# A three-layer graph network and an attention layer: the first graph's adjacency loaded in another order, its first layer multiplied group by group

### What is the reference?

```python
def _normalize_adj(adj):
    deg = jnp.sum(adj, axis=-1)
    dinv = jnp.power(deg + EPS, -0.5)
    return dinv[:, :, None] * adj * dinv[:, None, :]

def _gcn(x, adj_norm, W, b, act):
    z = jnp.einsum('bij,bjf->bif', adj_norm, x)
    z = jnp.einsum('bif,fo->bio', z, W) + b
    return act(z) if act is not None else z
...
    h = _gcn(x, adj_norm, W1, b1, jax.nn.relu) + x
    h = _gcn(h, adj_norm, W2, b2, jax.nn.relu) + h
    h = _gcn(h, adj_norm, W3, b3, None) + h
...
    # then attention over the same adj, on h
    h = jnp.einsum('bnd,ed->bne', x, W_w) + W_b
    e = jnp.einsum('bjl,bkl->bjk', h @ A, h)
    e = e + jnp.swapaxes(e, 1, 2)
    attention = softmax(jnp.where(adj > 0, e, NEG), axis=1) * adj
    h_prime = jax.nn.relu(jnp.einsum('bij,bjk->bik', attention, h))
    coeff = jnp.concatenate([x, h_prime], axis=-1) @ gate_w + gate_b
    return coeff * x + (1.0 - coeff) * h_prime
```

### What was edited?

Only the first graph's load and first layer are touched.

- The chunks come in the order 0, 4, 8, 12, 1, 5, 9, 13 and so on (`FIRST_ORDER`): four chunks together hold one group of 512 columns of every tile, the degrees of that group's nodes among them.
- A chunk is loaded by four DMAs of 128 partitions x 512 elements (before: 32 partitions x 4 x 512), all from SyncE's queue. The constants move to ScalarE's queue.
- Degrees, root and scaling run four times, for one group of nodes each.
- All 16 tiles of the first graph's first layer are multiplied in plain float32 by new code on TensorE, each product as soon as its column group and its tile's scaled `x` are there; the layer's `a_hi`, `a_lo` and `xs_lo` work is gone for this graph, and the counts of the semaphores are shifted for that.
- Every fourth chunk's row sums are all ScalarE's; they write to SBUF instead of PSUM.

```diff
+FIRST_ORDER = [q * G + g for g in range(G) for q in range(Q)]
+X_AT = (2, 6)
+WEIGHTS_K = 5
...
-        def load_first(eng, v, quadrants):
+        def load_first(sp, k):
...
-            rows = slice(v * FIRST_ROWS, (v + 1) * FIRST_ROWS)
-            for q in quadrants:
-                src = adj[0, rows, q * (N // Q):(q + 1) * (N // Q)].rearrange("(n c) j -> c n j", c=C)
-                eng.dma_start(first[v % NFIRST][q * C:(q + 1) * C], src).then_inc(s_first[v % NFIRST], 16)
+            row = FIRST_ORDER[k] * FIRST_ROWS
+            for n in range(FB):
+                src = adj[0, row + n * C:row + (n + 1) * C].rearrange("c (q j) -> q c j", q=Q)
+                sp.dma_start(first[k % NFIRST][:, n], src).then_inc(s_first[k % NFIRST], 16)
...
+        def first_root(act, g):
+            act.wait_ge(s_dsum0, g + 1)
+            part = slice(g * TG, (g + 1) * TG)
+            nc.scalar.activation(root[:, part], deg[:, part], ACT.Sqrt).then_inc(s_root0, 1)
+
+        def first_scaled(act, g):
+            act.wait_ge(s_x[g * TG // (T // 2)], 16 * Q)
+            act.wait_ge(s_dinv0, g + 1)
+            for t in range(g * TG, (g + 1) * TG):
+                nc.scalar.activation(xs_full[:, t], feat[:, t], ACT.Copy, scale=dinv[:, t:t + 1]).then_inc(s_xhi, 1)
...
         def tensor_layers(pe, b, end, more):
             for u in range(NU):
                 layer, since = UNITS[u][0], u % UL
+                if layer == 0 and not end:
+                    continue
...
         def _(sp):
+            for k in range(NFIRST_CHUNKS):
+                load_first(sp, k)
+                if k in X_AT:
+                    load_x(sp, 0, X_AT.index(k))
...
         def _(act):
+            act.dma_start(raw_ww[:], W_w).then_inc(s_const, 16)
...
+            for k in range(NFIRST_CHUNKS):
+                first_sums(act, k)
+                if k >= Q and k % Q == 0:
+                    first_root(act, k // Q - 1)
+                if k >= Q and k % Q == 1:
+                    first_scaled(act, k // Q - 1)
+            first_root(act, G - 1)
+            first_scaled(act, G - 1)
             graphs(act, scalar_layers, scalar_attention, scalar_end)
...
         def _(dve):
+            for k in range(NFIRST_CHUNKS):
+                turn_first(dve, k)
+                if k >= Q and k % Q == 0:
+                    first_degrees(dve, k // Q - 1)
+                    first_newton(dve, k // Q - 1)
...
+            def degree_sums(g):
+
+                pe.wait_ge(s_sum_act, Q * (g + 1))
+                pe.wait_ge(s_sum_dve, dve_sums(Q * g + Q - 1))
+                nc.tensor.matmul(bank(3)[:, g * T:(g + 1) * T], same_row[:], sums_of[:, g], start=True,
+                                 stop=True).then_inc(s_summed, 1)
+
+            def first_products(g, tiles_in):
+
+                for t in tiles_in:
+                    pe.wait_ge(s_xhi, t + 1)
+                    last = nc.tensor.matmul(ps_z[g], xs_full[:, t], natural(adj_t[:, t], g), start=t == 0,
+                                            stop=t == T - 1)
+                return last
+
+            def first_group(g):
+
+                pe.wait_ge(s_turned, TURNED_A_CHUNK * Q * (g + 1))
+                if g > 0:
+                    first_products(g, range(g * TG))
+                for i in range(g + 1):
+                    if i == G - 2:
+                        degree_sums(G - 1)
+                    first_products(i, range(g * TG, (g + 1) * TG))
...
+            degree_sums(0)
+            weights()
+            first_group(0)
+            degree_sums(1)
+            first_group(1)
+            degree_sums(2)
+            first_group(2)
+            pe.wait_ge(s_turned, NV)
             pe.wait_ge(s_swc, 2)
+            late = range(T - TG, T)
+            first_products(G - 1, range(T - TG))
+            first_products(0, late)
+            first_products(1, late).then_inc(s_unit, chunk_done(0, 0) + 1)
+            first_products(2, late)
+            weight_z(pe, 0, False, 0, 0)
+            first_products(3, late).then_inc(s_unit, UL - chunk_done(0, 0) - 1)
+            weight_z(pe, 0, False, 0, 1)
             graphs(pe, tensor_layers, tensor_attention, tensor_end)
```

More of the change, by code:

```diff
@@ L48, with dve_sums @@
 NFIRST = 6
-CONST_V, X_V, WEIGHTS_V = 2, 9, 9
-SP_QUADRANTS, ACT_QUADRANTS = (0, 1), (2, 3)
-ACT_AHEAD = NFIRST - 1
+FIRST_ORDER = [q * G + g for g in range(G) for q in range(Q)]
+X_AT = (2, 6)
+WEIGHTS_K = 5
+def dve_sums(k):
+    return sum(1 for i in range(k + 1) if i % Q != 0)
 RINGC = 3
@@ L87 @@
 SPLIT_PER_GRAPH = sum(SPLIT_UNIT)
+SKIPPED_UNITS = sum(SPLIT_UNIT[:UL])
+SKIPPED_TILES = T - len(NATIVE[0])
 def rank(u):
@@ L212, in gnn_kernel @@
         stage = [sb(f"stage{s}", [P, NB, P], F32, stage0 + s * NB * P * 4) for s in range(NSTG)]
+        pieces = [ring0 + s * N * 4 for s in range(RINGC)] + [stage0, place(N * 4)]
         first = [sb(f"first{i}", [P, FB, N // Q], F32, at)
-                 for i, at in enumerate([blk[1], blk[2], blk[3], ring0 + N * 4, ring0 + 2 * N * 4, stage0])]
-        pieces = [ring0 + s * N * 4 for s in range(RINGC)] + [stage0, place(N * 4)]
+                 for i, at in enumerate([blk[1], blk[3], ring0 + N * 4, ring0 + 2 * N * 4, stage0, pieces[-1]])]
         a_hi = [sb(f"a_hi{s}", [P, Q, 2 * P], F32R, at) for s, at in enumerate(pieces)]
@@ L226, in gnn_kernel @@
         row_sums = sb("row_sums", [P, N // C], F32, pair1)
+        summed_out = [deg_rows[2][:, 0:N // Q], deg_rows[2][:, N // Q:2 * (N // Q)], z_sb[0][:]]
         h_norm = [sb(f"h_norm{s}", [P, P], F32, place(P * 4)) for s in range(2)]
@@ L300, in gnn_kernel @@
         s_out = sem("s_out")
-        s_newton0 = sem("s_newton0")
+        s_newton0, s_dsum0, s_root0 = sem("s_newton0"), sem("s_dsum0"), sem("s_root0")
+        s_newton_first, s_dinv0 = sem("s_newton_first"), sem("s_dinv0")
         s_met_dve, s_met_sp = sem("s_met_dve"), sem("s_met_sp")
@@ L351, in gnn_kernel, with load_x @@
         OUT_INC = 16 * Q * len(OUT_PARTS)
-        def load_x(eng, b, half, quadrants=range(Q)):
+        def load_x(sp, b, half):
             t0, t1 = half * T // 2, (half + 1) * T // 2
-            for q in quadrants:
-                eng.dma_start(feat[q * C:(q + 1) * C, t0:t1], node_rows(x[b], q, t0, t1)).then_inc(s_x[half], 16)
+            for q in range(Q):
+                sp.dma_start(feat[q * C:(q + 1) * C, t0:t1], node_rows(x[b], q, t0, t1)).then_inc(s_x[half], 16)
         def load_rows(sp, b):
@@ L366, in load_rows @@
                              ).then_inc(s_rows[d % ROW_BUFS], 16)
-        def load_first(eng, v, quadrants):
[L370 to L373, removed]
-            rows = slice(v * FIRST_ROWS, (v + 1) * FIRST_ROWS)
-            for q in quadrants:
-                src = adj[0, rows, q * (N // Q):(q + 1) * (N // Q)].rearrange("(n c) j -> c n j", c=C)
-                eng.dma_start(first[v % NFIRST][q * C:(q + 1) * C], src).then_inc(s_first[v % NFIRST], 16)
+        def load_first(sp, k):
+            if k >= NFIRST:
+                sp.wait_ge(s_turned, TURNED_A_CHUNK * (k - NFIRST + 1))
+                sp.wait_ge(s_sum_act, k - NFIRST + 1)
+                sp.wait_ge(s_sum_dve, dve_sums(k - NFIRST))
+            row = FIRST_ORDER[k] * FIRST_ROWS
+            for n in range(FB):
+                src = adj[0, row + n * C:row + (n + 1) * C].rearrange("c (q j) -> q c j", q=Q)
+                sp.dma_start(first[k % NFIRST][:, n], src).then_inc(s_first[k % NFIRST], 16)
         def load_stage(sp, b, k, v):
@@ L439, in dinv_by_node @@
         def dinv_by_node(act, k, q):
-            act.wait_ge(s_newton, NEWTON * k + NEWTON)
+            act.wait_ge(s_newton, NEWTON * k)
             for s in range(TG):
@@ L449, in degree_root @@
         def degree_root(act, k):
-            act.wait_ge(s_dsum, k + 1)
+            act.wait_ge(s_dsum, k)
             nc.scalar.activation(root[:], deg[:], ACT.Sqrt).then_inc(s_root, 1)
@@ L457, in split_x @@
             if layer == 0 and t == 0:
-                act.wait_ge(s_dinv, b + 1)
+                act.wait_ge(s_dinv, b)
                 if end:
@@ L469, in wait_buffer @@
             layer, t, _ = UNITS[u]
+            if b == 0 and (before(u) is None or before(u) < UL):
+                eng.wait_ge(s_turned, NV)
+                eng.wait_ge(s_sum_act, NFIRST_CHUNKS)
+                eng.wait_ge(s_sum_dve, dve_sums(NFIRST_CHUNKS - 1))
+                eng.wait_ge(s_swc, 2)
             if before(u) is not None:
-                eng.wait_ge(s_unit, NU * b + before(u) + 1)
+                if b > 0 or before(u) >= UL:
+                    eng.wait_ge(s_unit, NU * b + before(u) + 1)
             elif BUFFER[u] < RINGC and end:
@@ L501, in scalar_layers @@
                 layer, since = UNITS[u][0], u % UL
-                if layer == 0:
+                if layer == 0 and end:
                     if since == 0:
@@ L509, in scalar_layers @@
                         split_x(act, b, end, 0, since - 1)
-                else:
```

(108 more changed lines are left out.)

### What did one profiled run look like?

How to read it: one execution, slowest core, us unless ns; L and a number is a source line. 1 busy time by engine, 2 the same in 40 slices (tenths; PEclk the granted TensorE clock), 3 DMA queues, 4 the chain that set the end, 5 groups by cost and what they waited for, 6 DMA issues and landing times.

```text
span 2282.0 us, 26053 instructions
## 1 busy us (share of the span) xinstructions
PE 2151.1 (94%) x8296; PEld 1449.8 (64%) x8296; DVE 1825.0 (80%) x2719; ACT 1593.2 (70%) x2495; POOL 591.1 (26%) x217
## 2 busy tenths in 40 slices
PE   0699999999999999999999999999999999999997
PEld 0477666766577755776657766677656766577754
DVE  5777879878898788987888878987779878898754
ACT  3687775877758777686757867587775877755474
POOL 0001460015500164011720127101470015500164
PEclk9999999999999999999999999999999999999999
DMA  9243476435845377453765428553475435830001
GB/s 263 88 147 123 108 168 153 160 130 130 174 129 174 105 159 172 136 176 97 162 148 161 161 76 194 128 185 123 106 168 152 159 129 131 176 81 1 35 14 43
DMA packets 357719, 303.81 MB, mean 133 GB/s; under 512 B 25680, under 2 KB 316624, under 8 KB 357584
## 3 DMA queue, kind: packets, MB, share of 16 engines
q1 hardware_dynamic: 334608, 285.37, 46.7%
q10 hardware_dynamic: 22976, 16.79, 3.0%
HBM read 276.89 MB, written 25.17 MB: 132 GB/s over the span
## 4 chain that ended last, share of the span: by engine, by line
PE 79%; DVE 14%; DMA 2%; issue 2%; POOL 1%; ACT 1%; SPq 1%; DVEq 0%; POOLq 0%; ACTq 0%
PE ps_z L992 17%; PE ps_z L880 14%; PE ps_z L887 10%; PE ps_z L889 10%; PE ps_z L891 9%; PE ps_e L976 4%; PE ps_e L978 4%; PE ps_e L980 4%; DVE a_lo L683 4%; DVE ps_e L703 2%; PE ps_e L902 2%; DMA first<-in_adj_dram 2%; DVE prob L814 2%; DVE feat L707 1%; PE ps_z L951 1%
## 5 line engine op out<-in xcount | busy, mean ns | idle before, releaser
L683 DVE TENSOR_TENSOR a_lo<-adj_t,a_hi 128x1024 fp32r<-128x1024 f32 x560 | 679.9, 1234 | 103.9 <-ACT a_hi L480 101.0
L480 ACT ACTIVATE a_hi<-adj_t 128x1024 fp32r<-128x1024 f32 x496 | 514.5, 1052 | 177.3 <-PE ps_z L891 176.1
L1026 POOL TENSOR_TENSOR prob<-prob,adj_t 128x2048 f32<-128x2048 f32 (+1 forms) x128 | 478.9, 3742 | 257.6 <-ACT prob L590 257.6
L992 PE MATMUL ps_z<-prob,h_norm 128*128 128x512 f32 x1024 | 459.6, 593 | 11.6 <-issue 10.4
L887 PE MATMUL ps_z<-a_hi,xs_lo 128*128 128x512 f32 x1120 | 411.3, 448 | 17.1 <-ACT gathered L496 8.4
L880 PE MATMUL ps_z<-adj_t,xs_full 128*128 128x512 f32 x832 | 381.6, 592 | 0.0
L889 PE MATMUL ps_z<-a_hi,xs_hi 128*128 128x512 f32 x1120 | 349.0, 393 | 0.0
L1015 POOL TENSOR_TENSOR feat<-feat,bias 128x512 f32<-128x512 f32 x32 | 66.5, 2077 | 1081.0 <-DVE xs_lo L668 1081.0
L891 PE MATMUL ps_z<-a_lo,xs_hi 128*128 128x512 f32 x1120 | 345.8, 390 | 0.0
L992 PEld LDWEIGHTS ps_z<-prob,h_norm 128*128 128x128 f32 x1024 | 192.9, 189 | 215.5 <-issue 206.1
L630 DVE STREAM_TRANSPOSE adj_t<-stage 128x1024 f32<-128x1024 f32 x224 | 269.5, 1228 | 20.1 <-POOL prob L1026 13.7
(11 more groups left out here) (88 smaller groups left out, 2139.2 us busy)
## 6 DMA issues: line engine op xcount, KB each, us to landing
deg_rows<-in_adj_dram SPq DMA_DIRECT2D x224, 512.0 KB, 4.5
stage<-in_adj_dram SPq DMA_DIRECT2D x896, 128.0 KB, 3.3
first<-in_adj_dram SPq DMA_DIRECT2D x32, 256.0 KB, 14.9
first<-in_adj_dram ACTq DMA_DIRECT2D x32, 256.0 KB, 13.0
x_dram<-feat SPq DMA_DIRECT2D x32, 256.0 KB, 2.4
feat<-in_x_dram SPq DMA_DIRECT2D x60, 128.0 KB, 3.8
h_dram<-h_rows SPq DMA_DIRECT2D x40, 192.0 KB, 2.2
h_in<-h_dram ACTq DMA_DIRECT2D x120, 64.0 KB, 3.3
```

The costliest lines, as they stand in the source:

```text
L480: nc.scalar.activation(a_hi[BUFFER[u]][:], half_columns(t, h), ACT.Copy).then_inc(s_hi_act, 1)
L683: nc.vector.tensor_tensor(a_lo[BUFFER[u]][:], half_columns(t, h), a_hi[BUFFER[u]][:].bitcast(F32), ALU.subtract).then_inc(s_lo, 1)
L992: last = nc.tensor.matmul(ps_z[g], h_norm[t % 2][:], natural(prob[t % RINGC][:], g), start=t == 0, stop=t == T - 1)
L1026: nc.gpsimd.tensor_tensor(r, r, adj_t[:, t, cols], ALU.mult).then_inc(s_prob, 1)
```

### What were the times without the change?

| | |
|---|---|
| time, median of 3 | 2284.97 us (2284.93 to 2286.39) |
| the profiled execution's own time | 2283.87 us |
| its span in the profile | 2282.0 us |
| PE busy | 2151.1 us (94%) |
| VectorE (DVE) busy | 1825.0 us (80%) |
| ScalarE (ACT) busy | 1593.2 us (70%) |
| GpSimd (POOL) busy | 591.1 us (26%) |
| granted TensorE clock, mean | 0.997 |
| PE busy in 10 us stretches, 0:10 to 70:80 | 0, 0, 0.69, 0, 0, 1.01, 0, 2.02 us |
| PE busy in 80:90 and after | 10.00 of 10 us |

### What happened to the run time?

Slower: a run takes 3.7% more time than it did.

The changed kernel takes 2368.74 us, median of 5 (2368.16 to 2369.77), against 2285.78 us before (median of 5): 1.0366 times as long, 95% interval 1.0353 to 1.0379. That is 83 us more, where 32 us less were forecast.

A forecast was written before the change was run, and what follows sets the result against it. Load, then TensorE, bounds the first 124 us: 65 us turned load + 24 products + 1 reaches the weights at 90 instead of 123.67, with perhaps 2 for slow products. 32 us saved gives 2253 us, range 2243 to 2268.

The forecast's parts named there:

- I estimate 300 for one queue over all partitions.: First graph's load: one queue over all partitions carries 300 GB/s, so about 18 MB need 60 us.
- All transposed at 65 us, with VectorE's work fitting under the load.: First load's transposes: VectorE's about 45 us and perhaps 10 more fit under the load; all is turned at about 65 us.
- 28 products, 24 us, stand behind the load.: TensorE in layer 1: four products of group 2, twelve of group 3 and twelve late ones remain, 24 us.
- Two microseconds for products that start slowly.: TensorE after an idle stretch: products run at about half pace, 0.85 us for a pair, which may cost 2 us.
- The way in which it ends slower: First load: one queue carries only 170 GB/s, the load ends at 108 us, time 2296 us; chance of slower 0.04.

### Why was the prediction wrong?

The prediction had the change save 32 us: the first adjacency would be loaded and transposed at 65 us, with 25 us of TensorE work left behind it. The measured change costs 83 us, and the main cause is one thing: the new chunk DMAs read a source pattern of 4 x 32 x 512, whose slowest (first) dimension is 4, and only four of the 16 DMA engines work on such a DMA. The load ran at 101 GB/s, with packets on 0.26 of the engines' time (the DMA share), where it had run at up to 347 GB/s with a share of 1.06. With the source pattern alone altered so that its slowest dimension is 128, the same kernel took 2253.86 us; with the whole shape of the old DMAs (32) put back 2276.21 us; with 2 instead of 4, 2532.51 us at a share of 0.13. And the new shape alone in the kernel before, from two queues, took 2391.18 us.

The Trainium skill states this on the page "DMA: Bandwidth & Descriptors", in the section "Why a DMA increments its semaphore by 16 and not by 1": the engines of a DMA number the largest k up to 16 that divides the slowest dimension, other than 1, of source and of destination. The runs agree at 2, 4, 32 and 128: the share times 16 is 2.1, 4.2, 17.3 and 16.6. Every destination had 32, 64 or 128 partitions, so the source decided. The same section of the Trainium skill says that on the hardware path a DMA takes the lowest-numbered k of the core's 16; the two queues that together carried only 103 GB/s agree with that.

Step by step:

- **"I estimate 300 for one queue over all partitions."** This step, the rate of the new load in GB/s, failed. It took rates from loads whose slowest dimension was 32 and carried them over to another access pattern, as if only bytes, packet size and queue counted. The new pattern has the same bytes, 2 KB packets and number of DMAs, and gave 101. The estimate named the 128 partitions of the destination; the source's 4 decided. One queue over all partitions was no obstacle: with the source altered to 128 rows the rate was 298 GB/s on average up to 62 us, and 382 in its fast part.
- **All transposed at 65 us, with VectorE's work fitting under the load.** It was 179.8 us, for the reason above. With the source altered to 128 rows the last transpose ended at 67.0 us, and there VectorE's own work set that end and not the load: the last chunk had landed at about 60 us.
- **28 products, 24 us, stand behind the load.** This held: the 28 products took 25.69 us, and the first product with the weights came 27.0 us after the last transpose, where before it came 51.7 us after. The gain of the reordering, 24.8 us, is in the measured time; it was outweighed by 107.9 us of load.
- **Two microseconds for products that start slowly.** Right in size. During the slow load TensorE worked in bursts, for instance 9.55 us of products and then 11.90 us idle, and the granted clock over 85 to 145 us was 0.63, between its two levels of 0.5 (1.2 GHz) and 1.0 (2.4 GHz). The final 28 products then took 25.69 us, against 24.13 where TensorE had worked on without a gap at 1.00: 1.6 us more. The 0.85 us pair that this step read shows the half pace only beside a later pair of the same split products, which takes 0.47 us.
- **The way in which it ends slower**: one queue carrying 170 GB/s, 2296 us. The place was right, the load, and the cause was not: two queues carried no more with this shape. Slower was given a chance of 0.04, and 170 GB/s was too kind, since it was set just below the worst slices of loads that had all 16 engines.

With the load mended, by the source altered to 128 rows, the sum comes out closer than its terms: 2253 us forecast, 2253.86 measured. The first product with the weights came at 93.53 us where 90 was forecast, because TensorE was still at its earlier plain float32 products until 69.3 us, later than the 65 us at which the last 28 were to begin; the 2 us for a slow start, which that kernel did not need, made up for part of it. So the agreement to 1 us is partly luck. That kernel shows what the change's order of work is worth when the load keeps up; it loads other elements of the first graph's rows, so it prices the reordering and is not a version of the kernel. Of the versions that compute the reference, DMAs of 32 partitions x 4 x 512 from one queue took 2276.21 us and from two queues 2265.05 us.

### What carries over to other kernels?

Before a DMA is reshaped, read the slowest dimension of its source and of its destination as they will be issued: 128 partitions on one side don't help if the other side's pattern begins with 4. In a profile, multiply the DMA share of a stretch by 16: a load on the critical path with a small whole number of engines busy, each at its usual rate, points to the shape of the DMAs. A second queue did not mend it here (103 GB/s from two), and no buffer was waited for. A rate from the trace holds for the access pattern that it was measured with; carry it to another only with a reason.

### What did the runs show that was not expected?

- Each DMA engine kept its rate when few worked: 101 GB/s on four is 25 GB/s each, 51 on two the same, 382 on sixteen 24.
- With all 16 engines busy the rate still depended on how a DMA lays out its rows. DMAs of 128 rows x 2 KB into 32 partitions x 4 pieces ran at 222 GB/s (share 1.08), and DMAs of the same source bytes into 128 partitions x 1 piece at 382 (share 1.04), both from SyncE's queue alone: packets took longer, not fewer engines. This is worth 22 us here (2276.21 against 2253.86 us), and part of it may lie in the kernel before too, whose early slices stood at 190 to 240 GB/s and whose late ones at about 350. Two queues on different quadrants got some of it back (2265.05 us). The order in which the source is read changed together with the destination, so that the 32 partitions are the cause is likely and not shown.
- A version that computes the reference, with all 16 engines at work on DMAs over 128 partitions, was not run; what it would take stays open.
